# One adaLN transformer block on eight cores: the written-out order of its stages is replaced by another one

## The chip, the cores and the metric

The kernel runs on the 8 cores of one Trainium2 chip. Each core handles 2 of the 16 batches of 1024 tokens, and no core talks to another. The time is the device time in microseconds of the slowest core, and a kernel's figure is the median of its runs.

## The reference

One block with width C = 256, 16 heads of 16 channels and a feed-forward width of 704, on `x` of 16 x 1024 x 256:

```
mod = silu(c) @ w_mod -> sa, ca, ga, sb, cb, gb      (per batch; |ga|, |gb| at least 0.25)
h = layernorm(x) * (1 + ca) + sa
x = x + ga * (causal_attention(h @ w_attn + b_attn) @ w_proj + b_proj)
h = layernorm(x) * (1 + cb) + sb
x = x + gb * fp4_linear(silu(fp4_linear(h, w_gate)) * fp4_linear(h, w_up), w_down)
```

`fp4_linear` first rounds its input and its weight: each block of 16 neighbouring values is divided by its largest magnitude over 6, rounded to the grid 0, 0.5, 1, 1.5, 2, 3, 4, 6, and multiplied back.

## The kernel before

Work is cut into small stages, and each of the five engines (TensorE "pe", ScalarE "act", VectorE "dve", GpSimd "pool", and the DMA queue of SyncE "sp") runs its own list of them. A stage of one engine waits by semaphores for those of the others that it needs.

*Front of a half batch (512 tokens).* `load_x` brings `x`; `ln1_stats` (DVE L1465 to L1472, then POOL L1081 and L1082 for the reciprocal root) and `ln1` (ACT L1230) normalize; `h_T` transposes (L1742) and splits the result into a high and a low part. `qk` and `v` are matmuls at L1752 (three passes of high and low parts). ACT and DVE write q and k to `parts` (L1253, L1484), and SP's `stack` (L979, three DMAs each, for keys and for queries of each of 4 groups of heads) puts them where the scores read them. `v` goes to `x_norm` (L1258) and by `v_spread` (L1269) to `v_ones`.

*Attention.* The query segments of a core are four, of 512 tokens, the last cut in two of 256. For each segment, group of four heads and block of 128 keys, PE computes `scores` (L1795), ACT takes the exponential (L1279), POOL zeroes the future with L1093 in the blocks on the diagonal only (elsewhere its stage `scores` returns without an instruction), and PE multiplies with the values in `values` (L1815, 8 matmuls). At the end of a group `y_out` (ACT L1286, SP L997 and L998) moves the sum away, `y_recip` (DVE L1492, SP L1005) makes reciprocals, and `y_norm` (L1505, L1508) scales two groups.

*Pair of 128-token tiles.* `load_res` (L959), `res_bias` (POOL L1103), `proj` (PE L1827, DVE L1517 and L1522), `ln2_stats` (DVE L1539 to L1546, POOL L1110), `ln2` (ACT L1297, DVE L1529), `x_quant` (four DVE operations: L839, L841, L843, L844), `x_abs` (ACT L849), `x_round` (DVE L854), `x_hold` (POOL L1118), `x_dequant` (POOL L1129 and L1130), and `xq_T` (PE L1836, ACT L1305, DVE L1561).

*Tile.* Twice `gate` and `up` (six matmuls each at L1752, wgu; ACT L1313, DVE L1569 and L1580), then `h_scale` (the same four lines as `x_quant`), `h_abs` (ACT L849), `h_round` (DVE L854), `h_hold` (POOL L1137), `h_dequant` (POOL L1148 and L1150 twice), `hq_T` (PE L1865 twice, ACT L1329, DVE L1598), `down` (PE L1752 with wdown, DVE L1610 frees its bank) and `res_out` (POOL L833). After two tiles SP does `store` (L1015). The last four tiles use unsplit weights: `w_whole` (POOL L1159, one instruction of 128x1536) sums the parts of w_down into `x_norm`, so it waits for the last `v_spread`; their `down` is at L1875.

*Weights.* During the first attention segments the feed-forward weights are loaded (`late_loads`, `load_down`), rounded (`w_scale`, `w_abs`, `w_round`) and transposed (`w_T`, L1735).

*PSUM.* The tile and front stages of PE share three banks `psW` in rotation (L1752's outputs, transposes, proj): a stage takes the bank of the third such stage before it, and waits until that one's last reader (mostly a DVE stage) is done.

*What sets the order.* `ORDER` (from L56) has one string per engine, one letter per stage; `STAGES` above it says which letter is which stage (s = scores, v = values, g = gate, u = up, h = hq_T, d = down, x = x_quant on DVE, and so on; `s` of "sp" is `stack`, `s` of "dve" is `h_scale`). The k-th occurrence of a letter is always the k-th stage of that name, so the strings only decide how the names interleave:

```python
queues = {name: iter(queue) for name, queue in self.queues[engine].items()}
taken[engine] = [next(queues[STAGES[engine][letter]]) for letter in ORDER[engine]]
```

`every_stage` then emits the stages of `plan[engine]` one after the other; the semaphore counts and the bank of each use are computed from the plan. `row_max` issues nothing in the pass that is timed.

Of the kernel before, what the change touches and what calls it, by code (L numbers as in the profile page):

```python
# [54 lines left out]

ORDER = {  # L56
    "pe": (
        "TTqqmrjVVossqssvsqsvrTvTvssVssvssvrsvsvqssvwssqvrvswssvVssvvswrvswssvqssvvssqsvssvTswTsvswsvrswv"
        "sVVwvssqvssvwssqvssvswwwssvsvrssvpvsspvssvqsqsvssvsTsxssvvgugrvvssTugsvssuvssgVssvvssusxsvvshrhs"
        "svvgussVssvvqdhhqrvvssdsspgsvvusrsvsgqvsspssvvugrusvvshqsshxsvvsrgssvvdussvvguvssvhhgrssvvdssvvu"  # L60
        "svvsrgssvvuxssvvhhsvvspgrssvvuguvvssdssvvhhgrssvvudgvvssuvsshxvvhssvgpruvvssguvvssdhvvsshgssvvdu"
        "hgrhssuvvdssvvxpvvssghussvvguvrsshvgssvvusvvsguvvssdhxvvhgugduhhgupgudxhhgugudhhgugudhhdhhcd"),
    "act": (
        "pnTTqqrVnVvssqsvssvqvsrTTbssysssVsbrssyqssbswqsrswsysbsVsnsrwsbsvsysqswsbssqssTsswsTswrwvbvssVvy"
        "VwssqssbssqwssswssswnrsswysslssqsxsqssssXTslsvggyrssTsgsxsasssgssssXVsshavhrssvgsyssqVshhqrvssvs"
        "vysgssvrslgsassyqssxrgsshyqssXvhssrlgsasysgsxsshhgrsysassssgrssyXsshsahsrgysgsssalssrhghsysxgsss"
        "hXsashsgrsysgslsahsshsgxshrhgyssasXssgshlsgsrshsyassgsxsgsshXyhagghhaglgxXhhgaghahgghahhh"),
    "dve": (
        "amiTTqqraMOrqqcTTWcraWcyqWrqwcwWcrwWycqwWqcTnwTyrwwyWcwaqWwqywnrwptwFlxyqXpqtQTlrgugxusXgTuogusy"
        "QhnrhoguqydhrhqndrptguslogypqxruXgtuhqQhsrlgoudyyxgunhhXyrsgoudrgnuQyshhrpgytougusodrlhyhgxduXgu"  # L70
        "shQhogrnptugusdlhohxgduyrhXhgusnoydQpytghrulgushoxguXngusdyhQhogguyduhhnsptogulxgXDudQsguogusdeo"
        "gugusdoHdfdR"),
    "pool": (
        "natnssssssssssssssssssssnssssssssssssssssssssnssssssssssseselsessssssdsxsssslssssssssdxsohssssss"
        "sssosshsrssrsssslsessosshssdxsssslssoshssrssssdsxssorsshssessssoswlsshrssssosshrssdxsesosssshlso"
        "srshsrdssxsessoshlssssroshdssxssssrohrelohrohrohrr"),
    "sp": (
        "ooLssssrwsrsrosysrysesyrsseSsyrsseasoyselsrelsnlsyeysrrssdesyressrtlsysyrressysenyasryeertlyryre"
        "tlyeryedrtelyeeryetyletftt"),
}  # L80

# [1867 lines left out]
```

How the kernel before makes its waits and increments, by code:

```python
        def at_least(eng, s, value):  # L649
            if value > 0:
                eng.wait_ge(s, value)
# [240 lines left out]
            def load_x(n, hf):  # L893
                if n:
                    sp.wait_ge(v_spread, v_spread_at(n - 1, NG - 1, hf) + 1)
                if n and n % B == 0:
                    wait_bank(sp, written, n - 1, ("down", NT - 1))
                tiles = slice(hf * HT, (hf + 1) * HT)
# [20 lines left out]
            def load_down(n):  # L920
                sp.wait_ge(attn_lo, 2 * CC)
                sp.dma_start(raw_down[:, :, 0:FF], w_down.rearrange("(k p) n -> p k n", p=P)).then_inc(
                    loaded["wdown"], 16)
# [1 line left out]
            def store_rows(n):  # L926
                sp.wait_ge(rows_made, ROWS_OPS)
                sp.dma_start(mod_dram, row_mods).then_inc(mod_stored, 16)
                sp.wait_ge(mod_stored, 16)
# [32 lines left out]
            def stack(n, g, ten, hf):  # L962
                u = g // 2
                wait_bank(sp, read, n, ("qk", u, ten, hf))
                if ten == 0 and n * NH + hf:
                    ago = n * NH + hf - 1
                    last = last_segment(ago // NH % B, ago % NH)
                    sp.wait_ge(scored, units_to(step_of(ago // NH, last, g, last_block(last)) + 1))
                if ten == 1 and n:
                    last = last_segment((n - 1) % B)
                    sp.wait_ge(scored, units_to(step_of(n - 1, last, g, last_block(last)) + 1))
                sp.wait_ge(places_set, 2 if hf == 0 else 3)
                dst, cols, order = ((qst, slice(0, HALF), Q_PARTS),
```

## Time and profile before

| what | value |
|---|---|
| median of 3 runs | 392.28 us (391.99 to 392.55) |
| the profiled execution's own time | 391.59 us |
| its span, first to last instruction, slowest core (core 2) | 389.7 us |
| spans of the other cores | 385.3 to 389.5 us |
| mean granted clock of TensorE by core | 0.960 to 0.972 |
| busy: PE, DVE, ACT, POOL | 338.6, 278.2, 252.4, 205.9 us |
| PE idle before 40 us, 40 to 338, after 338 | 15.1, 17.3, 19.0 us |

The slices of the page show the work by phase. PE is nearly full from the second to the ninth tenth of the span, with ACT next to it in the first half (exponentials) and DVE in the second (quantizing). In the timeline an instruction's row ends with the idle time of its engine before it and what ended it; a "PE ... [1.66 <-POOL prob L1093]" is a wait of TensorE for a mask. In a group the idle time stands behind the second bar.

### The profile page before, as it was taken

The numbers are of one execution on the slowest core, as the hardware profiler recorded it, in microseconds if no ns is written. First come the engines' busy times: TensorE is split into PE (matmuls) and PEld (weight loads), VectorE is DVE, ScalarE is ACT, GpSimd is POOL, SyncE is SP. The second block draws the span as 40 slices with busy tenths as digits, with TensorE's granted clock in tenths as the row PEclk, the third lists the DMA queues.
The fourth block names the chain that finished last, engine by engine and source line by source line (L and its number), as shares of the span: only waits on it lengthen the run. The fifth ranks groups of instructions, "written<-read, shape, count | busy, mean of one in ns | idle before, by whom it ended". The sixth has DMA issues, their size and how long they took to land. (4 is left out here: it accounts for less than half of the span.)

```text
span 389.7 us, 7802 instructions; the slowest of 8 cores (385.3 to 389.7 us)
## 1 busy us (share of the span) xinstructions
PE 338.6 (87%) x2591; PEld 228.4 (59%) x2591; DVE 278.2 (71%) x542; ACT 252.4 (65%) x390; POOL 205.9 (53%) x323
## 2 busy tenths in 40 slices
PE   0589879899989999999999999899999889757982
PEld 0578434445535465667557767566776657656851
DVE  5532478578676884835979958897998598887860
ACT  1614978999979998956867787655847665222320
POOL 8601355604054628664995686686584466461620
PEclk9996989999999999999999999999999999986997
DMA  7938463524445013435324420001011001100001
GB/s 187 303 82 180 92 152 76 109 61 87 138 111 176 1 23 75 82 67 137 72 45 98 114 61 12 5 27 37 9 32 46 2 9 35 31 0 27 3 0 63
DMA packets 27573, 27.95 MB, mean 72 GB/s; under 512 B 8678, under 2 KB 19588, under 8 KB 27524
## 3 DMA queue, kind: packets, MB, share of 16 engines
q1 hardware_dynamic: 27524, 27.36, 28.5%
q8 instruction: 23, 0.38, 0.4%
q14 instruction: 26, 0.21, 0.2%
HBM read 10.30 MB, written 2.11 MB: 32 GB/s over the span
## 5 line engine op out<-in xcount | busy, mean ns | idle before, releaser
L1279 ACT ACTIVATE prob<-psS 128x1024 f32<-128x1024 f32 (+2 forms) x160 | 146.2, 941 | 32.7 <-PE psS L1795 19.6
L1093 POOL TENSOR_SCALAR_AFFINE_SELECT prob<-prob 128x128 f32<-128x128 f32 (+1 forms) x176 | 66.9, 407 | 66.0 <-ACT prob L1279 65.5
L1752 PE MATMUL psW<-wgu,xqT 128*128 128x352 f32 x384 | 76.7, 347 | 9.8 <-DVE tanh_g L1569 6.2
L1815 PE MATMUL psY<-prob,v_ones 128*17 128x256 f32 (+1 forms) x960 | 80.2, 429 | 5.3 <-POOL prob L1093 5.0
L1752 PEld LDWEIGHTS psW<-wgu,xqT 128*128 128x128 f32 x384 | 64.7, 199 | 18.6 <-issue 10.1
L1795 PE MATMUL psS<-qst,kst 64*128 64x256 f32 (+1 forms) x480 | 64.3, 355 | 2.3 <-ACT prob L1279 1.8
L1795 PEld LDWEIGHTS psS<-qst,kst 64*128 64x128 f32 x480 | 36.3, 185 | 43.2 <-issue 24.5
L1815 PEld LDWEIGHTS psY<-prob,v_ones 128*17 128x17 f32 x960 | 18.5, 96 | 37.2 <-POOL prob L1093 14.1
L844 DVE SCALAR_TENSOR_TENSOR arena<-arena,by_blocks 128x704 f32<-128x704 f32 (+1 forms) x30 | 31.6, 1053 | 1.0
L1752 PE MATMUL psW<-hT,wqkv 128*128 128x512 f32 x96 | 28.6, 439 | 2.8 <-DVE hT L1478 2.8
L1150 POOL TENSOR_TENSOR arena<-arena,h_scales 128x64 f32<-128x64 f32 (+1 forms) x30 | 26.6, 886 | 2.4
L1752 PE MATMUL psW<-wdown,hqT 128*128 128x256 f32 x204 | 27.1, 285 | 0.0
L854 DVE SCALAR_TENSOR_TENSOR arena<-step,arena 128x704 f32<-128x704 bf16 (+1 forms) x22 | 20.3, 921 | 9.1 <-ACT step L849 9.0
L1752 PEld LDWEIGHTS psW<-wdown,hqT 128*128 128x128 f32 x204 | 25.3, 191 | 1.9 <-issue 1.2
L1148 POOL TENSOR_TENSOR arena<-arena,h_step 128x704 f32<-128x704 f32 x15 | 23.3, 1550 | 5.3 <-DVE arena L854 4.6
L839 DVE TENSOR_REDUCE by_blocks<-arena 128x44 f32<-128x704 f32 (+1 forms) x30 | 23.6, 787 | 1.6
L1752 PEld LDWEIGHTS psW<-hT,wqkv 128*128 128x128 f32 x96 | 18.5, 205 | 10.5 <-issue 6.7
L1313 ACT ACTIVATE tanh_g<-psW 128x352 f32<-128x352 f32 x32 | 14.8, 463 | 13.7 <-PE psW L1752 13.7
L833 POOL TENSOR_TENSOR x_res<-x_res,dn_gated 128x256 f32<-128x256 f32 x15 | 12.1, 808 | 21.4 <-DVE dn_gated L1610 21.4
L1569 DVE SCALAR_TENSOR_TENSOR tanh_g<-tanh_g,psW 128x352 f32<-128x352 f32 x32 | 16.5, 517 | 9.7 <-ACT tanh_g L1313 9.3
L1137 POOL TENSOR_SCALAR h_step<-step 128x704 bf16<-128x704 bf16 x15 | 13.6, 909 | 16.7 <-ACT step L849 15.9
L849 ACT ACTIVATE step<-arena 128x704 bf16<-128x704 f32 (+1 forms) x22 | 16.4, 747 | 8.2 <-DVE arena L844 8.1
(150 smaller groups left out, 513.1 us busy)
## 6 DMA issues: line engine op xcount, KB each, us to landing
kst<-parts_k SPq DMA_DIRECT2D x48, 128.0 KB, 2.4
qst<-parts_q SPq DMA_DIRECT2D x48, 128.0 KB, 2.5
x_norm<-x SPq DMA_DIRECT2D x4, 512.0 KB, 5.3
x_res<-x SPq DMA_DIRECT2D x8, 256.0 KB, 3.0
out<-x_res SPq DMA_DIRECT2D x8, 256.0 KB, 2.1
y_all<-y_raw SPq DMA_DIRECT2D x48, 32.0 KB
prob<-w_mod SPq DMA_DIRECT2D x1, 1024.0 KB, 11.0
rows<-mod_dram SPq DMA_DIRECT2D x4, 256.0 KB, 5.1
```

The costliest lines, as they stand in the source:

```text
L839: chain.add(nc.vector.tensor_reduce(amax, by_block(values), AX_X, ALU.max, apply_absolute_value=True)).done()
L844: chain.add(nc.vector.scalar_tensor_tensor(out=by_block(values), in0=by_block(values), scalar=1.0 / BELOW, in1=over_block(inv), op0=ALU.mu ...
L849: return nc.scalar.activation(dst, values, ACT.Abs, scale=TO_STEP)
L854: chain.add(nc.vector.scalar_tensor_tensor(out=values, in0=sizes, scalar=TO_STEP, in1=values, op0=ALU.max, op1=ALU.add))
L1093: ins = nc.gpsimd.affine_select(out=tile, in_=tile, compare_op=ALU.is_ge, fill=0.0, base=0, pattern=[[0, places], [1, P]], channel_multipl ...
L1148: done.add(nc.gpsimd.tensor_tensor(values, values, h_step[:, :], ALU.subtract)).done()
L1150: done.add(nc.gpsimd.tensor_tensor(by_block(dst), by_block(src), over_block(scale), ALU.mult))
L1279: nc.scalar.activation(weights(n, sg, g, kb, r), score_banks(n, sg, g, kb, r), ACT.Exp, scale=D ** -0.5).then_inc(exped, 1)
L1569: nc.vector.scalar_tensor_tensor(out=silu, in0=silu, scalar=1.0, in1=bank(n, "gate", t, s)[:, 0:GUW], op0=ALU.add, op1=ALU.mult).then_inc( ...
L1752: last = nc.tensor.matmul(out_ap, *((a, w) if weight_moves else (w, a)), start=(i == 0), stop=(i == len(todo) - 1))
L1795: last = nc.tensor.matmul(score_banks(n, sg, g, kb, r)[:, t, i * w:(i + 1) * w], kst[rows_of, g, m, kb * P:(kb + 1) * P], qst[rows_of, g, ...
L1815: last = nc.tensor.matmul(psY[j * M:j * M + D + 1, off:off + w], v_ones[:, kb, g * GH + j, :], weights(n, sg, g, kb, r)[:, t, i * w:(i + 1 ...
```

## The change

The instructions, their operands and the tiles are the same, apart from the rotation of the PSUM banks and the semaphore counts, which follow from the order.

```diff
--- before.py
+++ after.py
@@ -55,28 +55,28 @@
 
 ORDER = {
     "pe": (
-        "TTqqmrjVVossqssvsqsvrTvTvssVssvssvrsvsvqssvwssqvrvswssvVssvvswrvswssvqssvvssqsvssvTswTsvswsvrswv"
-        "sVVwvssqvssvwssqvssvswwwssvsvrssvpvsspvssvqsqsvssvsTsxssvvgugrvvssTugsvssuvssgVssvvssusxsvvshrhs"
-        "svvgussVssvvqdhhqrvvssdsspgsvvusrsvsgqvsspssvvugrusvvshqsshxsvvsrgssvvdussvvguvssvhhgrssvvdssvvu"
-        "svvsrgssvvuxssvvhhsvvspgrssvvuguvvssdssvvhhgrssvvudgvvssuvsshxvvhssvgpruvvssguvvssdhvvsshgssvvdu"
-        "hgrhssuvvdssvvxpvvssghussvvguvrsshvgssvvusvvsguvvssdhxvvhgugduhhgupgudxhhgugudhhgugudhhdhhcd"),
+        "TTqqrmjVoVssqssvsqsvrTsTvsvVssvssvrssvvqsswvssqvvrsswvssVvsvsrswvwsvssvsqsvssqsvsvsTswvsTwwvsvwr"
+        "ssVvsVqssvwvssqssvvsswwwssvsvrssvpvsspvssqsvvssqsvssTxvssvrgugvvssuTgssugsvvssVssvvsussxhhssvvrg"
+        "ssvvVssduqssvvrhhqssvvdgpssvsusvrvssgqvsspvvssughrsvvsussqxhssvvgurgvvssdvvsshussvvhrgssvvdvvssu"
+        "vssvgrsvvsusvvsxhvvsshgprussvvgussvvdssvvhhrgssvvudgvvssuhsvvsxhssvvrgpssvvuguvvssdhhssvvgdssvvh"
+        "ugrhssvvudxssvvpvvssghssvvugurvvsshgssvvugvvssusvvsdxvvhhgugdhhugpugduxhhgugudhhgugudhhcdhhd"),
     "act": (
-        "pnTTqqrVnVvssqsvssvqvsrTTbssysssVsbrssyqssbswqsrswsysbsVsnsrwsbsvsysqswsbssqssTsswsTswrwvbvssVvy"
-        "VwssqssbssqwssswssswnrsswysslssqsxsqssssXTslsvggyrssTsgsxsasssgssssXVsshavhrssvgsyssqVshhqrvssvs"
-        "vysgssvrslgsassyqssxrgsshyqssXvhssrlgsasysgsxsshhgrsysassssgrssyXsshsahsrgysgsssalssrhghsysxgsss"
-        "hXsashsgrsysgslsahsshsgxshrhgyssasXssgshlsgsrshsyassgsxsgsshXyhagghhaglgxXhhgaghahgghahhh"),
+        "pnTTqqrnVVssvqsvsvvsqsrTTbyssssssbrVssyssqswbqsrssywssbVvsnsrssysbsswswqssbqsssTwssTwswvwvrsbvVs"
+        "ysqsVsbsswsqssswswssnrssywsslssqvsxsssqssXTssrglgssTygsasxsgssssVsssXhssrhasssgVysqsshhqrssvvygv"
+        "sssslrssayssgqxssrvghssssyqvhXassglgyrsvsxsshshsrsgysassssgrsysssXvhahssgryssgsslshsarhgsysxgssh"
+        "ssXhssgarsysgsashlhsgshssgxrhyssasXsssgshsglryssahsgsgxssssaXyhhgghhgalgxXhghagahhggahhhh"),
     "dve": (
-        "amiTTqqraMOrqqcTTWcraWcyqWrqwcwWcrwWycqwWqcTnwTyrwwyWcwaqWwqywnrwptwFlxyqXpqtQTlrgugxusXgTuogusy"
-        "QhnrhoguqydhrhqndrptguslogypqxruXgtuhqQhsrlgoudyyxgunhhXyrsgoudrgnuQyshhrpgytougusodrlhyhgxduXgu"
-        "shQhogrnptugusdlhohxgduyrhXhgusnoydQpytghrulgushoxguXngusdyhQhogguyduhhnsptogulxgXDudQsguogusdeo"
-        "gugusdoHdfdR"),
+        "aimTTqaqrMOrqqcTTWcarWycqWqwyrcWwrcWwcqwWqcwrTTwnwwyyWcaqWqwrywwnptwFplxXqqrtQgyulgTusxToguXgyus"
+        "QrhohngduqrhhyqndptguslrxoqgpturghXyusqhyQoglxrgdunyrhhyuXsgoudrgnusQhhpgruotgusydlrhohxgdyXugus"
+        "yhQrhgoptnugusydhoyhlgxdhurgXhusnoQdpgythugusrlhoxggyXnuusdQhohgugydhhunsptoeglxguXDudQsgougusdo"
+        "gugusdofHddR"),
     "pool": (
-        "natnssssssssssssssssssssnssssssssssssssssssssnssssssssssseselsessssssdsxsssslssssssssdxsohssssss"
-        "sssosshsrssrsssslsessosshssdxsssslssoshssrssssdsxssorsshssessssoswlsshrssssosshrssdxsesosssshlso"
-        "srshsrdssxsessoshlssssroshdssxssssrohrelohrohrohrr"),
+        "nantssssssssssssssnsssssssssssssssssssssssssnssssssssssssesesssslsdsxsssssslssoshssdsssssxsssses"
+        "ssssohssrsrssssslsessosshssdxsssslssossshsrdssxssssorsssshewsssssohssslssrsosshsrdxsesssoshlossr"
+        "ssshrssssdxsesohrslssssossssshdxssrohreolhrohrohrr"),
     "sp": (
-        "ooLssssrwsrsrosysrysesyrsseSsyrsseasoyselsrelsnlsyeysrrssdesyressrtlsysyrressysenyasryeertlyryre"
-        "tlyeryedrtelyeeryetyletftt"),
+        "oossLrsssosrsyrsysrewsyserssSyrssaosyesredsllnssysrleyessersyrsestrslyryseyeyresrneytaslryssryre"
+        "ytleerytredlyeyreetylefttt"),
 }
 
 
```

## Rows read from the trace of the kernel before

**Rows 1.** The page: engines, and its group of TensorE operations that waited for masks.

```profile
PE 338.6 (87%) x2591; PEld 228.4 (59%) x2591; DVE 278.2 (71%) x542; ACT 252.4 (65%) x390; POOL 205.9 (53%) x323
...
L1815 PE MATMUL psY<-prob,v_ones 128*17 128x256 f32 (+1 forms) x960 | 80.2, 429 | 5.3 <-POOL prob L1093 5.0
```

**Rows 2.** Three stretches: length, then PE, PEld, DVE, ACT, POOL busy, clock, DMA.

```profile
40.00:140.00 100.00, 92.35 (x664) 45.80 (x662) 71.77 (x145) 90.97 (x138) 42.31 (x96) 0.98 0.41 97
140.00:240.00 100.00, 98.66 (x834) 65.22 (x834) 72.60 (x136) 76.56 (x117) 66.44 (x114) 1.00 0.33 76
240.00:338.00 98.00, 89.70 (x829) 67.77 (x822) 83.59 (x156) 58.47 (x89) 63.04 (x73) 1.00 0.09 24
```

**Rows 3.** Groups of DVE and POOL by shape (xcount, busy, mean ns), and the line L839.

```profile
L820 DVE SCALAR_TENSOR_TENSOR arena<-arena,w_scales 128x512 f32<-128x512 f32 x6 | 4.2, 706 | 0.2
...
L844 DVE SCALAR_TENSOR_TENSOR arena<-arena,by_blocks 128x512 f32<-128x512 f32 x14 | 15.5, 1106 | 0.5
...
L1545 DVE TENSOR_SCALAR var_eps<-mean_var 128x2 f32<-128x2 f32 x8 | 3.9, 489 | 0.3
...
L1150 POOL TENSOR_TENSOR arena<-arena,h_scales 128x704 f32<-128x704 f32 x15 | 21.2, 1414 | 1.2
...
L839 DVE TENSOR_REDUCE by_blocks<-arena x30: 627/854/889, 45.4 to 370.7; 128x44 f32<-128x704 f32 x16, 128x32 f32<-128x512 f32 x14
```

**Rows 4.** Timeline of PE at the start: start us, us, instruction, idle time before it.

```profile
37.44 0.73 PE L1795 MATMUL psS<-qst,kst 64*128 64x512 f32 x4 [0.46 <-DVE dn_gated L1411]
...
49.49 2.12 PE L1752 MATMUL psW<-wqkv,hT 128*128 128x256 f32 x12 [1.61 <-issue]
```

**Rows 5.** Timeline of POOL and PE, 61 to 74 us.

```profile
61.88 0.54 POOL L1093 TENSOR_SCALAR_AFFINE_SELECT prob<-prob 128x128 f32<-128x128 f32 x2 [1.47 <-ACT prob L1279]
...
69.62 1.01 POOL L1081 TENSOR_TENSOR rstd<-var_eps,power 128x4 f32<-128x4 f32 x1
...
73.39 0.84 PE L1815 MATMUL psY<-prob,v_ones 128*17 128x384 f32 x8 [1.66 <-POOL prob L1093]
```

**Rows 6.** Timeline of DVE and PE, 247 to 252 us.

```profile
247.70 1.67 DVE L844 SCALAR_TENSOR_TENSOR arena<-arena,by_blocks 128x704 f32<-128x704 f32 x1
...
250.23 0.89 DVE L854 SCALAR_TENSOR_TENSOR arena<-step,arena 128x704 f32<-128x704 bf16 x1 [0.86 <-ACT step L849]
...
251.60 1.20 PE L1752 MATMUL psW<-wgu,xqT 128*128 128x352 f32 x6 [1.71 <-DVE dn_gated L1610]
```

**Rows 7.** Timeline of DVE and PE, 285 to 304 us.

```profile
285.36 1.93 DVE L844 SCALAR_TENSOR_TENSOR arena<-arena,by_blocks 128x512 f32<-128x512 f32 x1
...
287.98 0.52 PE L1865 MATMUL psW<-ident,arena 128*128 128x128 f32 x3 [0.53 <-DVE tanh_g L1569]
...
303.68 0.55 PE L1865 MATMUL psW<-ident,arena 128*128 128x128 f32 x3 [2.23 <-POOL arena L1150]
```

**Rows 8.** Timeline of POOL and PE around w_whole.

```profile
239.56 0.84 PE L1815 MATMUL psY<-prob,v_ones 128*17 128x256 f32 x16
...
239.75 3.83 POOL L1159 TENSOR_TENSOR x_norm<-wdown 128x1536 f32<-128x1536 f32 x1
```

**Rows 9.** SP's stack DMAs, its store, the scores, and DVE in 198 to 226.4 us.

```profile
DMA to landing us min/median/max: 2.3/2.5/5.4
...
227.29 0.37 SPq L1015 DMA_DIRECT2D out<-x_res  x1
...
228.61 0.74 PE L1795 MATMUL psS<-qst,kst 64*128 64x256 f32 x8
...
198.00:226.40 28.40, 25.07 (x48) 1.00 0.33 80
```

**Rows 10.** The tail's two waits of PE, and the group of up on DVE.

```profile
343.41 3.39 PE L1752 MATMUL psW<-wgu,xqT 128*128 128x352 f32 x12 [4.68 <-DVE tanh_g L1569]
...
352.76 0.66 PE L1836 MATMUL psW<-ident,arena 128*128 128x128 f32 x4 [3.64 <-DVE arena L820]
...
L1580 DVE TENSOR_TENSOR arena<-tanh_g,psW 128x352 f32<-128x352 f32 x32 | 16.6, 518 | 6.5 <-PE psW L1752 5.5
```

## The prediction

> **What bounds the kernel now.** I read the page first: TensorE (PE) is busy 338.6 of 389.7 us, DVE 278.2, ACT 252.4, POOL 205.9, and of PE's idle time 5.0 us ended with a mask of POOL's L1093 [rows 1]. So PE leads and the question is where it idles, and for whom. The table of stretches answers the first half [rows 2]: PE idles 7.7 us in 40 to 140 (100 - 92.35), 1.3 in 140 to 240 and 8.3 in 240 to 338, 17.3 in all; the other 34 lie in the start and in the tail. From 40 to 140 ACT is the fullest engine beside PE (91.0 us), from 240 to 338 it is DVE (83.6 of 98). A new order can't shorten PE's own work, only these idle pieces.
>
> Then the groups of DVE and POOL, for the port [rows 3]. A 128x512 operation with two SBUF inputs takes DVE 706 ns in the group of L820 and 1106 on average over 14 in that of L844; that is 14 x 0.40 = 5.6 us in one group. L1545 takes 489 ns for two elements per partition. The reduction of L839 never takes more than 889 ns, for 704 elements. A single L844 takes 1.93 us [rows 7] where POOL multiplies in L1150 (1.41): 1.93 - 0.71 = 1.22, nearly all of the other instruction. So the waits for the port are there, an instruction long. The Trainium skill ("SBUF — State Buffer", Who interferes with whom) says that a DVE instruction with two SBUF inputs contends with a GpSimd instruction that reads SBUF, and that the later one blocks fully; the trace agrees by these 1.22 us. What counts is how much of it reaches PE.
>
> **The change, part by part.** Every instruction stays, so each term is a wait of PE that opens or closes. I compared the order strings letter by letter; the k-th letter of a name is the same stage in both. PE moves 269 of 476 stages, on average by one place. POOL's string looks more different than it is: off the diagonal its `s` issues nothing, and with those left out most stages move by one or two places, the third `n` by 6, the first `o` and `h` and the `w` by 3. So most collisions stay. The terms:
>
> 1. *Start.* `rows_T` goes between the two `v` stages of 12 matmuls, so its copy on DVE is hidden and PE's wait of 0.46 ahead of the first scores goes; before the wait of 1.61 at 49.49 one score stage changes places with the transposes [rows 4]: -0.4 and -0.2, together -0.6. SP issues two stacks ahead of the w_gate and w_up loads, which then start near 30. The first reader of these, L839, begins at 45.4 [rows 3]: nothing, under 15 us of cover; without it, the few us of the loads.
>
> 2. *Third `ln1_stats` on POOL.* Its 1.01 us at 69.62 (and a second operation) stood ahead of masks, and PE waited 1.66 at 73.39 for one of them [rows 5]. It moves in front of six masks, where POOL idled 1.47 at 61.88 [rows 5]. The exp ahead of that mask was late too: -1.0 (bounds 0 and -1.66).
>
> 3. *`down` ahead of `h_round` on DVE* (fifth tile). PE waited 1.71 at 251.60 for the bank that L1610 frees; L1610 stood behind an L854 that itself waited 0.86 for ACT, after an L844 of 1.67 [rows 6]. Now `down` stands right behind `h_scale`, whose L844 ended at 249.37, and the bank is free near 249.8: -1.6 (bounds -0.86 and -1.71).
>
> 4. *`gate` ahead of `x_quant`* at 285. PE waited 0.53 for the tanh_g behind the L844 of 1.93 [rows 7]: -0.5. `res_out` and the store come that much earlier, and through the reload of x_res PE's wait of 2.23 at 303.68 [rows 7] shrinks: -0.4 (bounds 0 and -0.5). What is left of it stays: POOL's order of h_hold and h_dequant is the same there.
>
> 5. *`w_whole` on POOL* (L1159, 3.83 us) moves ahead of two masks [rows 8]. These are late by at most 3.83, less one up stage (1.2, like the gate stage of [rows 6]) that PE now does ahead of the values at 239.56 that read them [rows 8]. It also starts earlier, once the last `v_spread` is done, which ACT now does just ahead of their exps. Bounds 0 and +2.6; I take +0.3, near the low end, since on ACT only one exp of 1 us lies between that `v_spread` and the first mask. In return it no longer meets the LN2 statistics on DVE ahead of term 3.
>
> 6. *Stacks on SP.* Of the eight stacks of the last 512 tokens the sixth now stands behind a `store`, the last two behind one more y_out. The store waits for POOL's `res_out` and was issued at 227.29. Then come its own 0.4, a load of rows of 0.4, and three DMAs 0.6 apart, the last of which lands 2.5 later: 227.3 + 0.8 + 1.2 + 2.5 = 231.8. The scores that read it were at 228.61 [rows 9]: 3.2 late, if DVE's chain to that store is as slow as before. Around it DVE idled 3.3 us in 198 to 226.4 (28.40 - 25.07) [rows 9], and `h_scale` of that tile is now ahead of three other stages, so there may be no wait at all. Bounds 0 and +3.2; I take +1.5, the middle.
>
> 7. *Tail.* PE has one gate/up stage less ahead of the last `proj`: up to 0.5 earlier. `check` (three operations) enters DVE's LN2 chain at a point where POOL and ACT have their steps of it, so it costs 0.1; one more `up` (L1580, 0.5) stands between the quantizing operations: together +0.6. PE's waits of 4.68 and 3.64 there [rows 10] keep their sum: +0.1 (bounds -1 and +2).
>
> Sum: -0.6 - 1.0 - 1.6 - 0.5 - 0.4 + 0.3 + 1.5 + 0.1 = -2.2 us. The profiled execution took 391.59 (span 389.7), 0.7 under the median of 392.28; -2.2 makes it 389.4, and the median 390.1. The many moves by one place I put at zero: in 140 to 240 PE has 98.7 us of work in 100 to hide them [rows 2].
>
> **A rule against the change.** L844 loses 1.22 us where L1150 has begun first [rows 3, 7]. A replay that is wrong by some tenths of a microsecond has the other one begin first, and plans for a wait that is elsewhere. The Trainium skill ("SBUF — State Buffer", Who interferes with whom) says so: "Issue order, not op shape, decides who blocks". By that rule alone terms 2 to 4 would be returned, which is rival B.
>
> **Rivals.**
> A. *All gains and no late stack.* Terms 1 to 4 are -4.1; 5 to 7 are zero, and a third of the other waits for masks (5.0 - 1.66 = 3.3) [rows 1, 5] goes: -5.2, 387.1. For it speaks DVE's idle time in 198 to 226; against it, that POOL's real order hardly moves.
> B. *The waits form again elsewhere.* Terms 2 to 4 are given back in new collisions: zero within 0.8, 392.3. For it: the collisions are too many to be ordered away; against it, terms 1 and 3 are no matter of the port.
> C. *Slower, by SP's queue.* The stack behind the store is 3.2 late, `w_whole` holds the two masks for its 2.6, and half of terms 1 to 4 are left (-2.0), with the tail at +0.1: +3.9, 396.2; with the masks covered by the longer wait, +1.3, 393.6. I put the case between, at 394.9. It decides where the store's issue comes less than 4.5 us (0.8 + 1.2 + 2.5) ahead of the scores: in the trace of before it is 1.3 (228.61 - 227.29).
> That the change does nothing is B: over all engines 61% of the entries move, so it isn't empty.
>
> **How the numbers follow.** My forecast (-1.0 to -3.6, 388.7 to 391.3) has 0.37, A 0.15, B 0.20, C 0.28. A measurement can tell this kernel from an equal one by about 0.2%, 0.8 us. Faster is the forecast and A, 0.52; the same is B, 0.20; slower is C, 0.28. The range of 386.8 to 395.0 reaches to A's value and to the middle of C's, and leaves out about 0.14 of C and 0.05 of A.
>
> **What would show it.** Term 2: no wait of PE over 1 us near 72, and L1081 followed by idle time. Term 3: L1610 right behind an L844, and no wait of PE for it near 250. Term 5: the masks near 240 directly behind L1159. Term 6: PE idle ahead of scores near 228, with ACT and POOL idle too and the landing of qst just before. Rival B: the mean of L844 at 128x512 still near 1.1 us and new waits of PE for DVE or POOL. The prediction is wrong in its mechanism if PE's idle time in 40 to 338 falls much while the waits of terms 2 to 4 stay, or if start or tail move by over 2 us.

## The result and the profile after

The changed kernel takes 402.97 us (median of 4 runs, 400.94 to 406.07) against 392.13 for the kernel before in the same rounds (4 runs, 391.70 to 392.55). The ratio is 1.0292, 95% interval 1.026 to 1.0325: 2.9% slower, outside the predicted range and on the other side of no change. The ratios are taken over the runs of both kernels, so they need not be the quotient of two medians (1.0276 here). They leave out the few runs, none of them of these eight, that fell in the chip's slower state, while the medians keep them. The profiled execution took 403.6 us with a span of 401.7 on core 7; the other cores span 392.1 to 400.0. Before, they lay within 385.3 to 389.7, so the change made the cores slower and also less alike.

The engines of the page and two of its groups, which answer to [rows 1] and to L844 in [rows 3]:

```profile
PE 342.4 (85%) x2591; PEld 230.9 (57%) x2591; DVE 270.3 (67%) x542; ACT 253.0 (63%) x390; POOL 206.2 (51%) x323
...
L1815 PE MATMUL psY<-prob,v_ones 128*17 128x256 f32 (+1 forms) x960 | 80.5, 437 | 5.1 <-POOL prob L1093 4.2
...
L1795 PE MATMUL psS<-qst,kst 64*128 64x256 f32 (+1 forms) x480 | 67.0, 367 | 11.0 <-ACT prob L1279 6.1
```

Read them against [rows 1]. DVE's busy time fell from 278.2 to 270.3 us with the same 542 instructions, and in the groups by shape L844 at 128x512 has a mean of 910 ns where it had 1106:

```profile
L844 DVE SCALAR_TENSOR_TENSOR arena<-arena,by_blocks 128x512 f32<-128x512 f32 x14 | 12.7, 910 | 0.5
...
L1545 DVE TENSOR_SCALAR var_eps<-mean_var 128x2 f32<-128x2 f32 x8 | 3.1, 389 | 0.3
```

So DVE's instructions are held up less, as the port in the replay was meant to bring about. The time did not follow. The same stretches as in [rows 2] (the third one two microseconds longer), on the slowest core:

```profile
40.00:140.00 100.00, 89.23 (x605) 44.14 (x606) 64.71 (x133) 84.89 (x128) 34.70 (x80) 0.93 0.44 107
140.00:240.00 100.00, 93.27 (x769) 61.26 (x767) 71.29 (x136) 74.75 (x114) 66.02 (x120) 1.00 0.28 65
240.00:340.00 100.00, 90.52 (x843) 66.94 (x844) 75.29 (x147) 62.30 (x93) 61.93 (x74) 0.95 0.12 30
```

In the first stretch PE did 605 matmuls where it had done 664, at a granted clock of 0.93 and not 0.98; in the second 769 for 834.

**Where the time came from.** The k-th `values` stage of PE is the same work in each kernel, so its start is a landmark. The median over the eight cores of each profiled execution, in us from the first busy instruction, which is 0.3 later than the zero of the timelines (columns 3 to 8 are the experiments below):

```
landmark          before  after   e1     e2     e3     e7     e5     e9
scores 0           36.9   36.3   36.2   36.5   36.7   36.4   37.0   36.8
values 3           46.4   50.9   46.4   50.1   46.9   46.6   46.4   46.3
values 15          76.9   79.4   74.9   78.5   75.3   75.0   76.7   76.7
values 25         102.3  105.8  101.5  105.0  101.7  101.5  102.1  102.1
values 45         156.9  161.7  158.8  160.0  159.1  159.9  158.2  156.8
values 65         211.5  215.9  213.0  214.1  213.2  214.1  217.4  211.5
values 79         233.9  246.2  243.2  237.0  236.0  244.2  239.5  233.8
values 90         260.7  272.9  269.8  266.4  265.0  270.9  267.3  260.2
gate 26           333.2  345.1  342.4  339.5  337.8  343.5  339.6  332.6
last down         377.9  386.9  384.2  382.3  379.6  385.3  382.9  377.5
```

The columns after, e1, e2, e3 and e7 have one string for PE, and so have before, e5 and e9. Between these two groups a few stages cross a landmark. In the new string two `scores` more lie between `scores` 0 and `values` 3; two `hq_T` and two `scores` more and one `w_T` less between `values` 25 and 45; one `gate` and one `hq_T` less and one `scores` more between 65 and 79; two `hq_T` and two `scores` more between 79 and 90. At `scores` 0, `gate` 26 and the last `down` the same stages lie behind in all columns.

Two jumps make up the loss: between `scores` 0 and `values` 3 (9.5 us before, 14.6 after, so +5.1) and between `values` 65 and 79 (22.4 before, 30.3 after, +7.9). The last 45 us, from `gate` 26 to the last `down`, are 2.9 shorter. Between `scores` 0 and `gate` 26, where the work is the same, PE idles 25.0 us for 16.9 (medians over the cores); the rest of the 12.5 us there is PE's own work, which takes 283.9 us for 279.9, with 17.1 us at the lower clock level for 3.4.

**First jump.** The timelines of SP, ACT and PE on core 7 (start, us, instruction, idle time before it and what ended it):

```profile
30.02 1.47 SPq L916 DMA_DIRECT2D arena<-w_gate  x1
31.54 0.55 SPq L918 DMA_DIRECT2D arena<-w_gate  x1
32.12 0.57 SPq L916 DMA_DIRECT2D arena<-w_up  x1
32.74 0.53 SPq L918 DMA_DIRECT2D arena<-w_up  x1
33.38 1.85 SPq L979 DMA_DIRECT2D kst<-parts_k  x3
...
42.77 0.69 ACT L1253 ACTIVATE parts_k<-psW,bias_cols 128x512 fp32r<-128x512 f32 x1 [3.34 <-DMA kst<-parts_k]
...
44.22 0.80 PE L1795 MATMUL psS<-qst,kst 64*128 64x256 f32 x4 [2.99 <-ACT prob L1279]
44.94 2.93 PE L1752 MATMUL psW<-hT,wqkv 128*128 128x512 f32 x6
```

The w_gate and w_up loads are now issued at 30 to 33 us, and the second group's k stack stands behind them. ACT may write the next k parts only when that stack has read the old ones; it waits 3.34, the exponential behind it is late, and PE idles 2.99 (0.92 to 3.47 over the eight cores). The k stack's three DMAs landed 6.6, 6.7 and 8.0 us after issue on this core, and 2.4 to 3.6 on the cores of the kernel before. Then comes a second loss: six matmuls of L1752 take 2.93, and the window from 44 to 52 has a granted clock of 0.66, a mix of the 2.4 GHz level with the 1.2 GHz one (0.90 on the slowest core before); at full clock the same six take 1.66 to 1.67 (the rows of experiments e4 and e7 below).

**Second jump.** Timelines of SP and PE on the same core:

```profile
235.90 0.39 SPq L1015 DMA_DIRECT2D out<-x_res  x1
236.40 0.40 SPq L935 DMA_DIRECT2D rows<-mod_dram  x1
236.91 0.59 SPq L979 DMA_DIRECT2D qst<-parts_q  x1
...
236.06 1.23 PE L1752 MATMUL psW<-wgu,xqT 128*128 128x352 f32 x6
241.73 0.80 PE L1795 MATMUL psS<-qst,kst 64*128 64x256 f32 x4 [4.44 <-DMA qst<-parts_q]
...
244.59 2.13 PE L1752 MATMUL psW<-wgu,xqT 128*128 128x352 f32 x6
```

This is term 6's place: a stack behind the store, and scores that wait for it. PE idles 4.44 (4.06 to 6.07 over the eight cores), and again the clock falls: from 225 to 260 all eight cores show a granted clock of 0.85 to 0.90, where before seven showed 1.00 and core 7 0.95. Six matmuls of L1752 take 2.13 where they took 1.23 just ahead of the wait.

### The profile page after: what moved, and what is told of

It reads as the page before. It is cut to its first block and busy times, and to the rows that moved or that the text cites. A ratio compares the mean times of both kernels' runs of the same rounds, so it can differ in the third digit from the quotient of the medians.

```text
span 401.7 us, 7797 instructions; the slowest of 8 cores (392.1 to 401.7 us)
## 1 busy us (share of the span) xinstructions
PE 342.4 (85%) x2591; PEld 230.9 (57%) x2591; DVE 270.3 (67%) x542; ACT 253.0 (63%) x390; POOL 206.2 (51%) x323
## 5 line engine op out<-in xcount | busy, mean ns | idle before, releaser
L1752 PE MATMUL psW<-wgu,xqT 128*128 128x352 f32 x384 | 74.7, 339 | 10.4 <-DVE tanh_g L1569 8.4
L1795 PE MATMUL psS<-qst,kst 64*128 64x256 f32 (+1 forms) x480 | 67.0, 367 | 11.0 <-ACT prob L1279 6.1
L1752 PEld LDWEIGHTS psW<-wgu,xqT 128*128 128x128 f32 x384 | 62.2, 192 | 19.9 <-issue 15.2
L1795 PEld LDWEIGHTS psS<-qst,kst 64*128 64x128 f32 x480 | 38.0, 193 | 55.8 <-issue 26.5
L1815 PEld LDWEIGHTS psY<-prob,v_ones 128*17 128x17 f32 x960 | 19.4, 97 | 35.3 <-POOL prob L1093 12.2
L1752 PE MATMUL psW<-hT,wqkv 128*128 128x512 f32 x96 | 30.6, 463 | 2.8 <-DVE hT L1478 2.8
L844 DVE SCALAR_TENSOR_TENSOR arena<-arena,by_blocks 128x704 f32<-128x704 f32 (+1 forms) x30 | 29.5, 983 | 1.0
L1137 POOL TENSOR_SCALAR h_step<-step 128x704 bf16<-128x704 bf16 x15 | 15.4, 1025 | 28.7 <-ACT step L849 28.1
L1150 POOL TENSOR_TENSOR arena<-arena,h_scales 128x64 f32<-128x64 f32 (+1 forms) x30 | 28.6, 954 | 2.4
L1752 PE MATMUL psW<-wdown,hqT 128*128 128x256 f32 x204 | 27.8, 290 | 0.6 <-DVE arena L1580 0.6
L1752 PEld LDWEIGHTS psW<-wdown,hqT 128*128 128x128 f32 x204 | 26.1, 196 | 2.2 <-issue 1.6
L1580 DVE TENSOR_TENSOR arena<-tanh_g,psW 128x352 f32<-128x352 f32 x32 | 16.4, 516 | 15.6 <-PE psW L1752 15.0
L854 DVE SCALAR_TENSOR_TENSOR arena<-step,arena 128x704 f32<-128x704 bf16 (+1 forms) x22 | 18.9, 861 | 11.5 <-ACT step L849 11.4
L1752 PEld LDWEIGHTS psW<-hT,wqkv 128*128 128x128 f32 x96 | 20.1, 221 | 9.6 <-issue 5.6
L839 DVE TENSOR_REDUCE by_blocks<-arena 128x44 f32<-128x704 f32 (+1 forms) x30 | 23.7, 789 | 1.8
## 6 DMA issues: line engine op xcount, KB each, us to landing
prob<-w_mod SPq DMA_DIRECT2D x1, 1024.0 KB, 12.1
```

What stands on the lines that cost most here:

```text
L839: chain.add(nc.vector.tensor_reduce(amax, by_block(values), AX_X, ALU.max, apply_absolute_value=True)).done()
L844: chain.add(nc.vector.scalar_tensor_tensor(out=by_block(values), in0=by_block(values), scalar=1.0 / BELOW, in1=over_block(inv), op0=ALU.mu ...
L854: chain.add(nc.vector.scalar_tensor_tensor(out=values, in0=sizes, scalar=TO_STEP, in1=values, op0=ALU.max, op1=ALU.add))
L1150: done.add(nc.gpsimd.tensor_tensor(by_block(dst), by_block(src), over_block(scale), ALU.mult))
L1580: nc.vector.tensor_tensor(hid[:, t % 2, GU_FIRST[s]:GU_FIRST[s] + GUW], tanh_g[:, k % 2, :], bank(n, "up", t, s)[:, 0:GUW], ALU.mult).then ...
L1752: last = nc.tensor.matmul(out_ap, *((a, w) if weight_moves else (w, a)), start=(i == 0), stop=(i == len(todo) - 1))
```

## The experiments

The letters of the diffs are those of `ORDER`; only the line that changes is shown. "Queue theory" is mine after the result: both jumps come from what SP issues ahead of stacks, and not from the orders of the four engines. A difference in points is one between two ratios to the kernel before, and is turned into us with its 392. Few runs stand behind some ratios, so the mean span over all cores of these same runs is a second measure, in us:

```
before  after   e1     e2     e3     e4     e5     e7     e8     e9
388.5   397.0   394.8  392.7  389.6  389.0  392.8  394.8  392.4  388.0
```

**e1: the loads first.** In the changed kernel, `L` goes back ahead of the first stack.

```diff
-        "oossLrsssosrsyrsysrewsyserssSyrssaosyesredsllnssysrleyessersyrsestrslyryseyeyresrneytaslryssryre"
+        "ooLssrsssosrsyrsysrewsyserssSyrssaosyesredsllnssysrleyessersyrsestrslyryseyeyresrneytaslryssryre"
```

> The changed kernel (median 402.97) with one letter of SP's string moved: the w_gate and w_up loads go back ahead of the first k stack. Queue theory (what SP issues late stands in the DMA queue ahead of what the scores need): the k and q stacks of the second group at 33 and 35 us no longer wait behind the loads' packets, so ACT's wait of 3.34 for the landing of kst at 42.77 and PE's gap of 2.99 at 44.22 go, with the slower clock behind them: 4 to 5 us faster, 398 to 399. Rival, as term 1 of the prediction had it (the loads' place costs nothing because their first reader comes 15 us later): 403 within 0.8. Second rival (the loss at 40 to 50 comes from the orders of ACT and DVE there): also 403, with the gap at 44 still open.

Measured: 401.1 us, ratio 1.0193 (1.0128 to 1.0259), so 1.0 point or 3.9 us less than the changed kernel, with intervals that nearly touch. The medians themselves lie 1.9 apart and the mean spans 2.2, so the gain is some 2 to 4 us, and 401.1 is above the 398 to 399 that were expected. In the landmarks the first jump is gone: `values` 3 at 46.4, as before, and `values` 15 at 74.9, 2.0 earlier than in the kernel before. Of the 4.5 us gained at `values` 3, 1.4 are returned between `values` 25 and 45 (57.3 for 55.9 in the changed kernel). The queue theory holds for this jump's place, and its 4 to 5 us are reached by the ratio at most; "the loads cost nothing" is refuted.

**e2: the stacks early.** In the changed kernel, the last three stacks of batch 2's second half go ahead of the store, the y_out transfers and the smaller ones that stand in front of them.

```diff
-        "oossLrsssosrsyrsysrewsyserssSyrssaosyesredsllnssysrleyessersyrsestrslyryseyeyresrneytaslryssryre"
+        "oossLrsssosrsyrsysrewsyserssSyrssaosyesredsllnssysrleyessersyrsestrslyryseyeyressssrneytalryryre"
```

> The changed kernel with three stacks of SP's queue (the last three of batch 2's second half) moved back ahead of the store and the y_out transfers that stand in front of them. Queue theory: PE's gap of 4.44 at 236.97, which ended with ACT's parts_q and a stack's landing, goes, with the slower clock after it: 4.5 to 6 us faster, 397 to 398.5. Rival, term 6 as the prediction sized it: 1.5 us (at most 3.2) faster, 399.8 to 401.5. Rival B's mechanism (waits form elsewhere): within 0.8 of 403, the gap moves to another instruction.

Measured: 399.66 us, ratio 1.0174 (1.0117 to 1.023), 1.2 points or 4.6 us less than the changed kernel (3.3 by the medians, 4.3 by the mean spans). The ratio is in the expected 4.5 to 6; the median stands at the edge of the rival's 399.8 to 401.5. From `values` 65 to 79 it takes 22.9 (30.3 in the changed kernel, 22.4 in the one before): 7.4 of the jump are gone. But 2.7 of it come back at once: from `values` 79 to 90 it takes 29.4 where the changed kernel took 26.7. So the place is worth some 7 us by itself and 3.3 to 4.6 in the whole.

**e3: both.** 

> Both edits of SP's string, loads first and stacks early, in the changed kernel. Queue theory: the two losses lie 190 us apart and add: 8.5 to 11 us faster than the changed kernel, 392 to 394.5, what is left over the kernel before (0 to 2.4) being the smaller gaps at 107 to 116 and 199 to 222. Rival (one loss hides the other, PE catches up in between): less than the larger of the two alone plus 2, 396 or more. Order and port theory (the loss lies in the new orders of DVE, POOL and ACT): over 399.

Measured: 395.46 us (10 runs), ratio 1.0072 (1.0039 to 1.0104), 2.2 points or 8.6 us less than the changed kernel (7.5 by the medians, 7.4 by the mean spans). The two gains add, as 3.9 + 4.6 by the ratios and 2.2 + 4.3 by the mean spans. The median lies between the 392 to 394.5 of the queue theory and the rival's 396. What is left over the kernel before is 0.4 to 1.0%, and it is not the smaller gaps alone that I had named. The landmarks show +2.8 from `values` 25 to 45 (57.4 for 54.6) and +2.2 from `values` 79 to 90 (29.0 for 26.8), but the larger part of that is the stages that crossed these landmarks: of the second, two `hq_T` and two `scores`, 2 x 0.52 + 0.74 = 1.8 us [rows 7, 9]. Over the equal work from `scores` 0 to `gate` 26 PE idles 20.3 us for 16.9, and 3.2 of these 3.4 come behind `values` 45 (12.1 for 8.9), in no single place. The tail gives 2.9 back.

**e4: the late loads alone, in the kernel before.** One letter again:

```diff
-        "ooLssssrwsrsrosysrysesyrsseSsyrsseasoyselsrelsnlsyeysrrssdesyressrtlsysyrressysenyasryeertlyryre"
+        "oossLssrwsrsrosysrysesyrsseSsyrsseasoyselsrelsnlsyeysrrssdesyressrtlsysyrressysenyasryeertlyryre"
```

> The kernel before (392.13) with one letter of SP's string moved: the w_gate and w_up loads go behind the first two stacks, as in the changed kernel, and nothing else. Queue theory: the later stacks of the first half batch stand behind the loads in the queue, ACT's k parts wait for a landing near 43 and PE idles about 3 us: 395 to 397, 3 to 5 slower. As term 1 of the prediction had it: 392 within 0.8. A third outcome, under 394: the place of the loads costs only together with the changed order of PE's or ACT's stages there.

Measured: 393.44 us (10 runs), ratio 1.0014 (0.9981 to 1.0047): the third outcome. `values` 3 stands at 46.6, 0.2 later than in the kernel before. My 395 to 397 is a miss. The rows of ACT and PE on core 4, the one with the longest wait:

```profile
41.20 0.69 ACT L1253 ACTIVATE parts_k<-psW,bias_cols 128x512 fp32r<-128x512 f32 x1 [1.50 <-DMA kst<-parts_k]
...
42.64 0.50 PE L1795 MATMUL psS<-qst,kst 64*128 64x256 f32 x4 [0.93 <-ACT prob L1279]
43.07 1.66 PE L1752 MATMUL psW<-hT,wqkv 128*128 128x512 f32 x6
```

The mechanism is the same one: the k stack lands 5.3 to 6.9 us after issue, and ACT waits for it. But the wait is 0 to 1.5 us over the eight cores, not 1.2 to 3.7. The stack is issued at 32.0 to 33.4 here and at 33.1 to 34.3 in the changed kernel, while PE's first scores stand at 37.1 here and 36.6 there (medians, from the same zero): the changed kernel brings the transfer later and its reader earlier. At 0.93 us of idle time on this core the clock stays up (six matmuls in 1.66); behind 2.99 it did not. So the loads' place costs much only together with the rest of the new start.

**e7: the loads later still.** In the changed kernel, behind the first four stacks.

```diff
-        "oossLrsssosrsyrsysrewsyserssSyrssaosyesredsllnssysrleyessersyrsestrslyryseyeyresrneytaslryssryre"
+        "oossrssLsosrsyrsysrewsyserssSyrssaosyesredsllnssysrleyessersyrsestrslyryseyeyresrneytaslryssryre"
```

> The changed kernel with the w_gate and w_up loads one step later still on SP: behind the first four stacks instead of behind the first two. Queue theory (the loads cost by the stacks queued behind them, not by their own reader): the second group's k stack is issued near 30 again and lands in 2.5 us, ACT's wait of 3.34 for it and PE's gap of 2.99 at 44.22 go, 4 us faster than the changed kernel up to the first v block, 399 to 401 in all. Rival (the loads are late for their reader L839 or their traffic slows other transfers): moving them later makes it worse, over 403.

Measured: 400.66 us, ratio 1.0183 (1.0134 to 1.0232), like e1, and within the expected 399 to 401. `values` 3 stands at 46.6. Timelines of SP, ACT and PE on core 2:

```profile
31.22 1.83 SPq L979 DMA_DIRECT2D kst<-parts_k  x3
...
35.02 0.59 SPq L916 DMA_DIRECT2D arena<-w_gate  x1
...
39.15 0.69 ACT L1253 ACTIVATE parts_k<-psW,bias_cols 128x512 fp32r<-128x512 f32 x1
...
41.33 1.67 PE L1752 MATMUL psW<-hT,wqkv 128*128 128x512 f32 x6
```

The loads start 5 us later than in the changed kernel, and ACT doesn't wait, on any core. So neither their own reader nor their late start costs anything that shows: it was the two stacks behind them. This settles the first jump.

**e8: w_whole back behind the masks.** On top of e3, POOL's `w` goes behind two masks (of the four `s` that it passes, two are on the diagonal).

```diff
-        "ssssohssrsrssssslsessosshssdxsssslssossshsrdssxssssorsssshewsssssohssslssrsosshsrdxsesssoshlossr"
+        "ssssohssrsrssssslsessosshssdxsssslssossshsrdssxssssorsssshesssswsohssslssrsosshsrdxsesssoshlossr"
```

> The changed kernel with both edits of SP's string (measured at a ratio of 1.0072) and w_whole moved back behind the two masks on POOL, as in the kernel before. Theory: PE's gap of 1.3 at 248.8, which ended with the mask directly behind L1159, goes: 1 to 1.5 us faster, a ratio of 1.003 to 1.005. Rival, term 5 at the prediction's +0.3: no difference over 0.5 us, because the next wait (res_bias, 3.8 us of POOL idle for a load of x) holds the same stages: 1.007.

Measured: 397.76 us (6 runs), ratio 1.0141 (1.0104 to 1.0179), about 0.7 point above e3 (the intervals touch at 1.0104; the mean spans are 392.4 and 389.6), and from `values` 79 to 90, where the change is, 30.3 us for 29.0. Both expectations miss. First the timeline of e3 on core 2 (POOL, then PE): the mask stands directly behind L1159, and PE waits 1.32 for it, as term 5 said.

```profile
244.08 3.47 POOL L1159 TENSOR_TENSOR x_norm<-wdown 128x1536 f32<-128x1536 f32 x1
247.50 1.94 POOL L1093 TENSOR_SCALAR_AFFINE_SELECT prob<-prob 128x256 f32<-128x256 f32 x4
...
248.77 1.13 PE L1815 MATMUL psY<-prob,v_ones 128*17 128x256 f32 x16 [1.32 <-POOL prob L1093]
```

Then e8 on core 4 (POOL, DVE, PE):

```profile
245.14 3.45 POOL L1159 TENSOR_TENSOR x_norm<-wdown 128x1536 f32<-128x1536 f32 x1
...
245.60 3.54 DVE L1522 TENSOR_TENSOR x_res<-x_res,arena 128x512 f32<-128x512 f32 x1
249.06 0.51 DVE L1569 SCALAR_TENSOR_TENSOR tanh_g<-tanh_g,psW 128x352 f32<-128x352 f32 x1
...
249.72 1.51 PE L1752 MATMUL psW<-wgu,xqT 128*128 128x352 f32 x4 [2.54 <-DVE tanh_g L1569]
```

Without the wait for the mask, PE waits 2.54 for a gate stage, because L1522, which takes 0.69 where it is not held up, takes 3.54: it began 0.46 after L1159 and ended 0.55 after it. That is the port, at its full price, 2.85 us, and it is so on all eight cores: L1522 takes 3.53 to 3.87 and PE waits 2.52 to 2.87. The Trainium skill ("SBUF — State Buffer", Who interferes with whom) says that a DVE instruction with two SBUF inputs contends with a GpSimd instruction that reads SBUF, and that the later one waits for the whole of the other; these two rows agree. The order of e3 avoids this on seven cores (L1522 takes 0.78 to 1.71), at up to 1.6 us of wait for the mask. On core 6 it does not: L1522 begins 0.6 us after L1159 and takes 3.40, and PE waits 3.27.

**e5: POOL's new string alone, in the kernel before.** The diff is that of POOL in the change.

> The kernel before with POOL's new string alone: the third ln1_stats six masks earlier (term 2) and w_whole ahead of two masks (term 5), every other engine as before. By the prediction's terms: -1.0 and +0.3, 391.4; in the trace PE's wait of 1.66 near 72 gone and at most 2.6 new near 240. Rival (POOL's new order fits only the new orders of the others, and costs more here than it brings): 393.5 or more, with new waits for masks or for L1150. Rival B (the waits form again): 392 within 0.8.

Measured: 397.38 us (7 runs), ratio 1.011 (1.0076 to 1.0145): the first rival holds. Between `values` 45 and 55 (not in the table) it takes 35.1 for 30.4. The timeline of POOL and PE on core 4:

```profile
167.06 1.52 POOL L1148 TENSOR_TENSOR arena<-arena,h_step 128x704 f32<-128x704 f32 x1
168.66 1.75 POOL L1150 TENSOR_TENSOR arena<-arena,h_scales 128x64 f32<-128x64 f32 x2
170.36 1.27 POOL L1093 TENSOR_SCALAR_AFFINE_SELECT prob<-prob 128x128 f32<-128x128 f32 x4
...
170.96 0.84 PE L1815 MATMUL psY<-prob,v_ones 128*17 128x384 f32 x8 [2.94 <-POOL prob L1093]
```

An `h_dequant` stage now stands ahead of masks whose exponentials ACT had finished by 166.6, and PE waits 2.94 to 2.96 for them on all eight cores. In the changed kernel the strings of PE and ACT were changed with POOL's. So this one string is priced only together with the others', and a difference against e5 isn't a price of terms 2 and 5.

**e9: the three moves priced as gains, in the kernel before.** The third `n` six masks earlier on POOL, `d` ahead of `o` (`h_round`) and `g` ahead of `x` (`x_quant`) on DVE:

```diff
-        "QhnrhoguqydhrhqndrptguslogypqxruXgtuhqQhsrlgoudyyxgunhhXyrsgoudrgnuQyshhrpgytougusodrlhyhgxduXgu"
-        "shQhogrnptugusdlhohxgduyrhXhgusnoydQpytghrulgushoxguXngusdyhQhogguyduhhnsptogulxgXDudQsguogusdeo"
+        "QhnrhoguqydhrhqndrptguslogypqxruXgtuhqQhsrlgoudyyxgunhhXyrsgoudrgnuQyshhrpgytougusdorlhyhgxduXgu"
+        "shQhogrnptugusdlhohgxduyrhXhgusnoydQpytghrulgushoxguXngusdyhQhogguyduhhnsptogulxgXDudQsguogusdeo"
...
-        "natnssssssssssssssssssssnssssssssssssssssssssnssssssssssseselsessssssdsxsssslssssssssdxsohssssss"
+        "natnssssssssssssssnssssssssssssssssssssssssssnssssssssssseselsessssssdsxsssslssssssssdxsohssssss"
```

> The kernel before with only the three moves that the prediction priced as gains: the third ln1_stats on POOL in front of six masks (term 2, -1.0), the fifth down ahead of res_out's neighbour and h_round on DVE (term 3, -1.6), one gate ahead of x_quant on DVE (term 4, -0.5 and -0.4). By the prediction's terms: -3.5, 388.6, a ratio of 0.991. Rival B (each wait forms again at the next stage): a ratio of 0.998 to 1.002, with the waits of 1.66 and 1.71 gone from their places all the same. Rival (terms 2 and 3 right, term 4 lost to the next collision): 0.9935.

Measured: 391.89 us (14 runs), ratio 0.9982 (0.9961 to 1.0002). That is -0.7 us where the prediction's terms give -3.5, and the interval holds no change: rival B. PE's waits on core 6, with DVE's rows between them:

```profile
72.05 0.84 PE L1815 MATMUL psY<-prob,v_ones 128*17 128x384 f32 x8 [1.30 <-POOL prob L1093]
...
246.99 1.67 DVE L844 SCALAR_TENSOR_TENSOR arena<-arena,by_blocks 128x704 f32<-128x704 f32 x1
248.59 0.41 DVE L1610 TENSOR_TENSOR dn_gated<-psW,rows 128x256 f32<-128x256 f32 x1
...
249.14 1.20 PE L1752 MATMUL psW<-wgu,xqT 128*128 128x352 f32 x6
251.52 0.90 PE L1795 MATMUL psS<-qst,kst 64*128 64x256 f32 x8 [1.18 <-ACT prob L1279]
```

The wait near 72 went from 1.66 [rows 5] to 1.30 (on every core, within 0.02), though POOL's two operations no longer stand ahead of the mask: the exponential on ACT is what comes last. The wait of 1.71 for L1610 [rows 6] is gone, with L1610 right behind L844, and 2.4 us further on PE waits 1.18 for an exponential, where there had been no wait over 0.7. The wait of 0.53 for tanh_g near 288 [rows 7] is gone too, but 0.67 to 0.82 of wait for L1610 stand in its place on the eight cores. By the landmarks the three moves bring 0.2 up to `values` 15, 0.4 from `values` 79 to 90 and nothing after.

## Why the prediction was wrong

**The step that failed first is in term 1:** "The first reader of these, L839, begins at 45.4 [rows 3]: nothing, under 15 us of cover". The cover of the loads' reader is real (e7 starts them 5 us later still, at no cost). But the order of a queue has two prices, and I took one: how late the moved transfers are for their readers. The other is how late everything behind them becomes. The stacks stood at 29.7 and 32.5 before and at 33.4 and 35.3 after, they share the DMA engines with 1.4 MB of weights, and their reader is ACT's next write to the parts. It cost 4.5 us at `values` 3 (the changed kernel against e1), 2.0 as idle time and the rest as a slower clock, and 2 to 4 us in the whole, where the term had nothing. The other half of term 1, -0.6, came as put: the first scores stand 0.6 earlier, and the wait of 1.61 [rows 4] is 1.40 to 1.42 in e1. By e4's shorter waits the earlier scores may have made the fault worse; this wasn't tested by itself.

**The second failure is the size of term 6.** Place, instruction and mechanism were as put: the store, the load of rows, the stack behind it. I took +1.5 out of 0 to +3.2, since DVE's idle time might bring the store forward. Against PE it didn't: PE was ready at 237.29, 1.39 after the store's issue; before, it was 1.3. By the prediction's own sum the wait is then 0.8 + 1.2 + 2.5 - 1.39 = 3.1. The trace has 4.44: the landing took 3.3 and not 2.5, and the three DMAs were issued from 1.0 after the store. Behind it came the clock, which no term had: together 7.4 at `values` 79 against e2, of which 4.4 are idle time, and 3.3 to 4.6 in the whole. The two queue places are 7.4 to 8.6 of the 10.8 us (e3). So rival C had the right sign and, of the two places, the second, at a third of the measured +10.8 in its worst case of 3.9; it had been given 0.28. The prediction's own sign of a wrong mechanism ("if start or tail move by over 2 us") was met by both.

**Terms 2 to 4** were right that the waits of 1.71 and 0.53 go and that the one of 1.66 shrinks, and wrong in what that is worth: -0.7 us for the three (e9), not -3.5. For term 2 the bound of ACT ("The exp ahead of that mask was late too") was seen, and should have been taken as the price. For term 3 what is late next wasn't named, and it is an exponential. Term 4 brought nothing that the landmarks show: a wait for L1610 took the place of the 0.53, and the stretch from `values` 90 to `gate` 26 takes 72.4 for 72.5. Its 2.23 at 303.68 was the wait of one core; the others of the kernel before had 0 to 1.1 there, and e9's have 0.25 to 1.98. A price read from the slowest core alone can be that core's accident.

**Term 5** (+0.3) had the mask directly behind L1159, as it came, at 1.32 us on core 2 of e3. Its clause "In return it no longer meets the LN2 statistics" was the bigger half, with another instruction held up: L1522, by 2.85 us. With the stage moved back alone the kernel is no faster but 0.7 point slower (e8).

**Term 7** was +0.1 within -1 and +2; the tail is 2.9 shorter, so even its low bound was short. The waits that answer to [rows 10], on core 7:

```profile
360.13 2.10 PE L1752 MATMUL psW<-wgu,xqT 128*128 128x352 f32 x6 [4.88 <-DVE tanh_g L1569]
...
367.23 0.66 PE L1836 MATMUL psW<-ident,arena 128*128 128x128 f32 x4 [0.77 <-DVE arena L820]
```

"Keep their sum" was wrong: 4.68 and 3.64 became 4.88 and 0.77. Over the cores the second wait was 2.44 to 3.65 and is 0.65 to 0.77. PE's whole idle time in the tail fell by 1.3 us (11.4 to 10.1), and its own work there takes 31.8 us for 33.3, with 6.8 us at the lower clock level where there had been 10.2 (medians). I priced what the gate stage lost and not what `p` ahead of it made earlier; that this is the cause is a reading of the strings and wasn't tested.

**The moves by one place**, put at zero, hold the rest. With both queue faults mended (e3) the new order is 1.6 us ahead at `values` 15, 2.2 behind at `values` 45, 4.6 behind at `gate` 26 and 1.7 behind at the end; of the first two, some 0.4 and 1.3 are stages that crossed the landmark. Part of it has a name: e3's PE waits 1.6 us at 111 on core 2 (0.9 to 1.2 on three others, less on the rest) for DVE, which stood 2.79 waiting for a load of x. The load was issued at 98.9 with a stack right behind it and took 7.8 us until its reader ran (6.1 on core 7, with the same neighbour); before, 5.4. That is again a neighbour on SP's queue, but this place was not tried by itself. Why PE idles 3.2 us more between `values` 45 and `gate` 26 stays open. So does a mix: the new start and the new tail around the old middle would give about -1.6 and -2.9 by the landmarks if they add, and e2 shows how far a gain at one place can be from the gain in the whole. It was not tried. No kernel of this study is shown to be faster than the one before; e9's interval ends at 1.0002.

## What to carry to other kernels

When a transfer moves in a queue, price the transfers behind it as well as its own reader: issue to landing went from between 2.4 and 3.6 us to between 5.9 and 8.0 for a stack of 128 KB a DMA that had 1.4 MB put in front of it. A replay that has one shared thing in it does not protect from another: here the port was in it, and how late transfers land behind others was what decided. What the replay assumed for that is not on record. And take a wait of PE that ends with one engine as worth only what is left until the next latest releaser.

## What the runs showed of the hardware beyond what was expected

A wait in an otherwise full PE can cost more than itself. At `values` 3 a kernel with 2.0 us more of idle time is 4.5 us behind e1, and at `values` 79 one with 4.4 more is 7.4 behind e2 (medians over the cores). Behind 2.99 us idle the window from 44 to 52 us has a granted clock of 0.66, six matmuls of L1752 take 2.93 for 1.66, and behind 4.44 the cores stand at 0.85 to 0.90 from 225 to 260. Behind 0.93 (core 4 of e4) nothing falls. The length of the wait alone does not settle it: behind the 1.61 near 49.5 us in the kernel before [rows 4], cores 0, 2, 5 and 7 show 0.57 to 0.64 from 50 to 54, and the other four 1.00. The cores also drift apart, by 9.6 us in span in the changed kernel for 4.4 before and 4.9 in e3; that the clock is the reason wasn't shown.

A memset seems to hold DVE up. In the changed kernel DVE's L1395, of 8 elements per partition, takes 1.91 us under POOL's L1074, and 0.17 in the kernel before:

```profile
28.88 3.51 POOL L1074 MEMSET kst<- 128x4096 f32 x1
...
30.51 1.91 DVE L1395 TENSOR_SCALAR gate_sizes<-gate_sizes 128x8 f32<-128x8 f32 x1
```

L1395 ends at 32.42, 0.03 after L1074. It takes 1.66 to 1.93 us on all eight cores, and 0.17 to 0.19 before. That the two are linked is read from these rows and wasn't tested by itself.
